# A two-layer graph kernel: the row's follow-up one slot later, more early products, other buffers, other loads and row order

## The chip, the cores and the metric

The kernel runs on one core of a Trainium2 chip. The metric is the device time of one execution in microseconds (us). A core has a matrix engine (PE), a vector engine (DVE), a scalar engine (ACT), a general engine (POOL, here used only to start transfers) and a queue engine (SP) that starts the large transfers. Each engine runs its own instructions in the order in which they are written, and waits on semaphores that others raise.

## The reference, cut to what matters

There are 8192 nodes with 128 features each, and a full 8192 x 8192 matrix `adj` in float32.

```python
# layer 0
msg = x @ W + B
sens = exp(-(1/adj - 1)**2 / (2 * 0.5 * 0.5))
x1 = layernorm(x + where(adj < 1, sens, 0) @ msg)
# layer 1 (hyperbolic): a chain of norms, tanh and artanh over each row of x1
x_tangent = logmap0(mobius_add(mobius_matvec(weight, x1), bias))
y = chain2(adj @ x_tangent)                  # again norms, tanh, relu
out = layernorm(x1 + y)
```

Both layers multiply by the whole of `adj`, 256 MB. Layer 1 needs the tangents of all rows before any row of its sum is complete, but a part of the sum over columns that are ready can be made earlier.

## The kernel before, in words

`adj` is cut into 16 x 16 blocks of 512 x 512, called pairs here, 1 MB each. Names with (i, b) mean row i of blocks and column b; a number n = 16 i + b is a slot of the first part.

**The first part** walks over all 256 slots. For a slot, SP loads the pair into one of `NA` = 7 buffers `pair`. ACT makes three passes over 128 x 2048 elements: a logarithm (L412, `logs`), an exponential (L418, `inverses`) and another exponential (L424, `exps`). DVE makes two: L605 (`halves`) and L611 (`masks`). The weights live in `NX` = 5 buffers `wt`. PE then multiplies them with the messages (L897, `layer0`), four float32 products of 512 columns, which the trace shows as eight records. When a row of 16 slots is complete, the row's follow-up, `lift`, runs spread over the next row: DVE adds (L621, `o_t`), PE turns it and multiplies by the weights (L905, L907), DVE takes statistics (L626) and goes through some twenty small steps with ACT's small ones between them, and writes the tangents `tan` of that row at step 24 (L721). DVE's step 1 (L621) stands behind `masks` of slot 0, PE's lift behind `layer0` of slot 0, and DVE's step 4 (L626) behind `halves` in slot 2.

In the same part PE makes **early products** of layer 1, also eight records each: of the pair that is loaded anyway (`own`, L924) or of one that SP loads again into `NO` = 3 buffers `other` (L937). Which, and in which slot, is settled by a planner, `early_jobs`, in numbers of its own: a slot is `SLOT` long, a product costs `PRODUCT`, PE's lift `LIFT`, and a product is placed only where PE stays less than `LAG` behind (`ROW_LAG` near the end of a row). It places none in slot 15. It places 123 products, 57 own and 66 loaded. A finished group of sums is copied out by DVE (L734) and added up in memory by POOL (L361).

**The second part** goes through the 133 pairs that are left (`LATE`), in the order of rows. The pairs of the first row of this part, and the fifth pair of each later row that has as many, are multiplied whole in float32 (L989, eight records); the other 110 are split by ACT and DVE into a part rounded to float32r and the rest (L492 and L777, each in two halves of a pair) and cost PE twelve records of 512 columns (L979 to L981). For the splitting ACT and DVE also split the tangents (L484, L770), the last row's when its lift is over. The end of a row's sum, `land`, is a chain on PE, DVE and ACT in ten and four stages that stand at fixed half slots (`LAND_VECTOR`, `LAND_SCALAR`), rows at least `LAND_APART` half slots apart. POOL stores the row's output (L393).

**The opening** loads the pair (0, 0), three small arrays, the pair (0, 1) and then x in four pieces of 1 MB, with four small arrays and the pairs (0, 2) and (0, 3) between them. PE's messages of column b need the piece with that column.

Of the kernel before, what the change touches and what calls it, by code (L numbers as in the profile page):

```python
# [12 lines left out]
NX = 5  # L13
# [15 lines left out]
SLOT, PRODUCT, LIFT, LAG, ROW_LAG = 5.55, 3.43, 2.3, 5.0, 2.0  # L29
FLUSH, TAN_SLOT = 3, 13  # L30


def early_jobs():
# [6 lines left out]
    for n in range(NB * NB):  # L40
        i, b = divmod(n, NB)
        now = max(now, n * SLOT) + PRODUCT + (LIFT if i and b == 0 else 0.0)
        if b == NB - 1 or now + PRODUCT - (n + 1) * SLOT > (ROW_LAG if b == NB - 2 else LAG):
            continue
        ready = i - 1 if b < TAN_SLOT else i
# [41 lines left out]
LATE = [(r, b) for r in range(NB) for b in range(NB) if (r, b) not in EARLY]  # L87
# [25 lines left out]
NO = 3  # L113
# [9 lines left out]
LAND_VECTOR = (4, 9, 10, 12, 14, 16, 16, 17, 20, 21)  # L123
LAND_SCALAR = (9, 12, 13, 19)


LAND_APART = 14
# [5 lines left out]
assert all(LAND_FROM[r] + LAND_TENSOR <= 2 * ROW_ENDS[r + 1] for r in range(NB - 1))  # L133
SLOTS = LAND_FROM[-1] + max(LAND_VECTOR)

# [4 lines left out]
def gnn_kernel(nc, x_cols, adj, w0, b0, w1, w1_cols, b1, eye, center, x1_dram, part_dram, out):  # L140
# [8 lines left out]
    with ExitStack() as ctx:  # L149
# [54 lines left out]
        xcol_loaded = [sem(f"xcol_loaded{i}") for i in range(4)]  # L204
# [6 lines left out]
        out_stored = sem("out_stored")  # L211
        bias_sq = sem("bias_sq")
# [89 lines left out]
        def _(sp):  # L302
# [4 lines left out]

            load(0, 0)
            for dst, src in ((w0_sb, w0), (b0_sb, b0), (b1_sb, b1)):
                sp.dma_start(dst, src).then_inc(small_loaded, 16)  # L310
            load(0, 1)
            for i in range(4):
                cols = slice(i * N // 4, (i + 1) * N // 4)
                sp.dma_start(x_col[:, cols], x_cols[:, cols]).then_inc(xcol_loaded[i], 16)
                if i == 0:
                    for dst, src in ((w1_sb, w1), (w1c_sb[:, 0:P], w1_cols), (eye_sb[:, :], eye),
                                     (center_sb[:, :], center)):
                        sp.dma_start(dst, src).then_inc(eye_loaded, 16)
                if i < 2:
                    load(0, i + 2)  # L320
# [9 lines left out]
            for n in range(4, NB * NB):  # L330
                for j, r, b in before.get(n, []):
# [6 lines left out]
            for m, (r, b) in enumerate(LATE):  # L338
# [5 lines left out]
                sp.dma_start(pair[(NB * NB + m) % NA][:, :, :], adj[r, b]).then_inc(adj_loaded[(NB * NB + m) % NA], 16)  # L344
# [3 lines left out]
        def _(pool):  # L348
# [31 lines left out]
            def load_sums(i):  # L380
                pool.dma_start(part[:, i % 2, :], part_dram[i]).then_inc(part_loaded[i % 2], 16)
# [656 lines left out]
```

## Time and profile before

| what | value |
|---|---|
| three runs, median (lowest to highest) | 1851.17 us (1849.61 to 1851.56) |
| the profiled execution's own time | 1851.06 us |
| its span in the profile | 1849.2 us |
| PE, DVE, ACT busy | 95%, 93%, 91% of the span |
| first part: DVE's L621 of the last row starts | 1440.34 us |
| second part: last stores issued | 1845.55 us |

The span goes from the first to the last recorded instruction or transfer; 1.9 us of the execution's own time lie outside of it. A matmul's record is longer than the time by which the next one follows it, so the pace of PE is read from the starts of records, and so is that of ACT and DVE. An engine that is busy nearly all the time need not set the time: it is the one that waits for nobody that does.

### The profile page before, as it was taken

The page shows a single profiled execution, that of the slowest core. Times are in us where ns is not written, and L with a number is a line of the kernel's source. Part 1 is how long each engine was busy: PE and PEld are TensorE (multiplying, and loading weights), DVE is VectorE, ACT ScalarE, POOL GpSimd, SP SyncE. Part 2 cuts the span into 40 slices and gives each one's busy share as a digit, 9 for nine tenths or more (in the row PEclk, how much of TensorE's full clock was granted, in tenths as well). Part 3 has the DMA queues.
Part 4 walks back from the last instruction along what each step waited for, and adds up shares of the span by engine and source line. Part 5 has one row for each costly group of instructions (what it writes and reads, how often), then busy time and mean ns, then how long its engine had stood idle before and what let it go on. Part 6 is the DMA issues. An engine that isn't in the chain of part 4 may idle for free.

```text
span 1849.2 us, 14879 instructions
## 1 busy us (share of the span) xinstructions
PE 1752.8 (95%) x4925; PEld 902.7 (49%) x4925; DVE 1716.4 (93%) x2225; ACT 1686.0 (91%) x1409; POOL 70.4 (4%) x120
## 2 busy tenths in 40 slices
PE   5877999999999999999999999999999999999996
PEld 3433434343444444444444444444444577767774
DVE  6999999999999999999999999999999699999998
ACT  8999999999999999999999999999998477677774
POOL 0000000000000000000000000000000000000000
PEclk8998999999999999999999999999999999999998
DMA  7555777787778886768676766656665899999993
GB/s 310 205 181 219 287 272 294 268 298 255 287 248 309 284 293 243 268 247 288 224 273 203 273 256 244 233 219 230 224 233 205 322 388 404 399 364 393 406 399 149
DMA packets 77741, 513.15 MB, mean 277 GB/s; under 512 B 9312, under 2 KB 10208, under 8 KB 18912
## 3 DMA queue, kind: packets, MB, share of 16 engines
q1 hardware_dynamic: 67104, 481.78, 69.3%
q0 software_dynamic: 10560, 30.42, 5.7%
q8 instruction: 39, 0.64, 0.1%
q14 instruction: 38, 0.31, 0.1%
HBM read 494.34 MB, written 17.83 MB: 277 GB/s over the span
## 4 chain that ended last, share of the span: by engine, by line
ACT 45%; PE 30%; DVE 15%; issue 8%; DMA 2%; SPq 0%; POOL 0%; DVEq 0%; ACTq 0%
ACT wt L412 16%; ACT wt L424 14%; ACT wt L418 14%; PE acc L897 10%; PE acc L924 5%; DVE pair_lo L777 5%; DVE wt L605 3%; PE acc L981 3%; PE acc L979 3%; PE acc L980 3%; PE acc L989 3%; DVE wt L611 2%; DMA pair<-in_adj 2%; PE acc L937 1%; DVE row L850 1%
## 5 line engine op out<-in xcount | busy, mean ns | idle before, releaser
L897 PE MATMUL acc<-wt,msg 128*128 128x512 f32 x2048 | 924.4, 600 | 65.0 <-DVE wt L611 64.9
L897 PEld LDWEIGHTS acc<-wt,msg 128*128 128x128 f32 x2048 | 387.3, 192 | 571.0 <-issue 481.4
L605 DVE SCALAR_TENSOR_TENSOR wt<-pair,wt 128x2048 f32<-128x2048 f32 x256 | 585.5, 2287 | 84.4 <-ACT wt L418 84.0
L611 DVE SCALAR_TENSOR_TENSOR wt<-pair,wt 128x2048 f32<-128x2048 f32 x256 | 584.5, 2284 | 0.0
L412 ACT ACTIVATE wt<-pair 128x2048 f32<-128x2048 f32 x256 | 485.0, 1895 | 11.0 <-DMA pair<-in_adj 9.8
L424 ACT ACTIVATE wt<-wt 128x2048 f32<-128x2048 f32 x256 | 485.1, 1895 | 1.7 <-DVE wt L605 1.7
L418 ACT ACTIVATE wt<-wt 128x2048 f32<-128x2048 f32 x256 | 484.9, 1894 | 0.0
L492 ACT ACTIVATE pair_hi<-pair 128x1024 fp32r<-128x1024 f32 x220 | 224.2, 1052 | 49.4 <-PE acc L981 47.9
L777 DVE TENSOR_TENSOR pair_lo<-pair,pair_hi 128x1024 fp32r<-128x1024 f32 x220 | 258.9, 1216 | 3.1 <-ACT pair_hi L492 1.7
L937 PE MATMUL acc<-other,tan 128*128 128x512 f32 x528 | 237.4, 592 | 0.0
L924 PE MATMUL acc<-pair,tan 128*128 128x512 f32 x456 | 205.0, 592 | 0.0
L979 PE MATMUL acc<-pair_hi,tan_hi 128*128 128x512 f32 x440 | 178.7, 406 | 2.6 <-DVE pair_lo L777 2.6
L981 PE MATMUL acc<-pair_hi,tan_lo 128*128 128x512 f32 x440 | 171.5, 390 | 0.0
L980 PE MATMUL acc<-pair_lo,tan_hi 128*128 128x512 f32 x440 | 171.3, 389 | 0.0
L937 PEld LDWEIGHTS acc<-other,tan 128*128 128x128 f32 x528 | 99.8, 190 | 122.9 <-issue 122.9
L924 PEld LDWEIGHTS acc<-pair,tan 128*128 128x128 f32 x456 | 86.3, 190 | 106.7 <-issue 106.7
L979 PEld LDWEIGHTS acc<-pair_hi,tan_hi 128*128 128x128 f32 x440 | 82.7, 188 | 24.0 <-issue 5.5
L980 PEld LDWEIGHTS acc<-pair_lo,tan_hi 128*128 128x128 f32 x440 | 82.7, 188 | 19.6 <-issue 3.3
L981 PEld LDWEIGHTS acc<-pair_hi,tan_lo 128*128 128x128 f32 x440 | 82.6, 188 | 17.4
L989 PE MATMUL acc<-pair,tan 128*128 128x512 f32 x184 | 81.5, 592 | 0.0
L361 POOL DMA_DIRECT2D early_sums<-part x36 | 26.4, 733 | 944.8 <-DVE part L734 944.5
L989 PEld LDWEIGHTS acc<-pair,tan 128*128 128x128 f32 x184 | 34.7, 190 | 37.9 <-issue 36.9
(143 smaller groups left out, 649.3 us busy)
## 6 DMA issues: line engine op xcount, KB each, us to landing
pair<-in_adj SPq DMA_DIRECT2D x389, 1024.0 KB, 5.1
other<-in_adj SPq DMA_DIRECT2D x66, 1024.0 KB, 6.9
early_sums<-part POOLq DMA_DIRECT2D x36, 256.0 KB, 4.2
tan<-in_x_cols SPq DMA_DIRECT2D x4, 1024.0 KB, 13.5
x_in<-in_x_cols POOLq DMA_DIRECT2D x16, 256.0 KB, 3.6
x_rows<-row POOLq DMA_DIRECT2D x16, 256.0 KB, 5.6
x_in<-x_rows POOLq DMA_DIRECT2D x16, 256.0 KB, 6.4
part<-early_sums POOLq DMA_DIRECT2D x16, 256.0 KB, 7.2
```

Of the source, the lines that this page charges most:

```text
L412: nc.scalar.activation(wt[n % NX][:, :, :], pair[n % NA][:, :, :], ACT.Ln, bias=TINY_R).then_inc(ln_ready, 1)
L418: nc.scalar.activation(wt[n % NX][:, :, :], wt[n % NX][:, :, :], ACT.Exp, scale=-2.0).then_inc(inv_ready, 1)
L424: nc.scalar.activation(wt[n % NX][:, :, :], wt[n % NX][:, :, :], ACT.Exp, bias=-2.0, scale=4.0).then_inc(e_ready, 1)
L605: v.scalar_tensor_tensor(buf, pair[n % NA][:, :, :], 0.5, buf, ALU.subtract, ALU.mult).then_inc(z_ready, 1)
L611: v.scalar_tensor_tensor(buf, pair[n % NA][:, :, :], 1.0, buf, ALU.is_lt, ALU.mult).then_inc(w_ready, 1)
L777: v.tensor_tensor(pair_lo[j % NS][:, HALVES[u], :], pair[(NB * NB + m) % NA][:, HALVES[u], :], pair_hi[j % NS][:, HALVES[u], :].bitcast(f3 ...
L897: last = mm(acc0[odd][:, :], msg[:, b, t, :], wt[(i * NB + b) % NX][:, t, :], start=(b == 0 and t == 0), stop=(b == NB - 1 and t == T - 1))
L924: mm(acc1[i % 2][:, :], tan[:, b, t, :], pair[(i * NB + b) % NA][:, t, :], start=(b == OWN[i][0] and t == 0), stop=(b == OWN[i][-1] and t ...
L937: last = mm(sums[:, :], tan[:, c, t, :], other[j % NO][:, t, :], start=(n == taken[0][0] and t == 0), stop=(n == taken[-1][0] and t == T - 1))
L979: mm(acc, hi, pair_h, start=(b == row[0] and t == 0), stop=False)
L980: mm(acc, hi, pair_l, start=False, stop=False)
L981: last = mm(acc, lo, pair_h, start=False, stop=(b == row[-1] and t == T - 1))
```

## The change

- The follow-up of a row is moved one slot later from row 2 on (`behind`), on ACT, DVE and PE.
- The planner counts a lift of 1.8 where it counted 2.3, allows a lag of 4.5 where it allowed 5.0, and of 5 where it allowed 2.0 near the row's end; it may use slot 15; groups are copied out two slots behind their last product (`FLUSH`) where it was three. It places 129 products, 48 own and 81 loaded, and 127 pairs are left, 21 whole and 106 split.
- `NX` is 6 and `NO` is 4.
- x comes in five pieces, the first two of half the size, and three of them between later pairs.
- The second part takes the rows in the order `ROWS`. Its first row, 14, has 7 pairs left, where the first row before, row 0, had 9.
- The landings are 16 half slots apart, with some stages up to two half slots later. The last row's output is stored by SP.

```diff
-NX = 5
+NX = 6
-SLOT, PRODUCT, LIFT, LAG, ROW_LAG = 5.55, 3.43, 2.3, 5.0, 2.0
-FLUSH, TAN_SLOT = 3, 13
+SLOT, PRODUCT, LIFT, LAG, ROW_LAG = 5.55, 3.43, 1.8, 4.5, 5
+FLUSH, TAN_SLOT = 2, 13
+def behind(i):
+    return 1 if i >= 2 else 0
-        now = max(now, n * SLOT) + PRODUCT + (LIFT if i and b == 0 else 0.0)
-        if b == NB - 1 or now + PRODUCT - (n + 1) * SLOT > (ROW_LAG if b == NB - 2 else LAG):
+        now = max(now, n * SLOT) + PRODUCT + (LIFT if i and b == behind(i) else 0.0)
+        if b == NB - 1 and not behind(i + 1):
             continue
-        ready = i - 1 if b < TAN_SLOT else i
+        if now + PRODUCT - (n + 1) * SLOT > (ROW_LAG if b >= NB - 2 else LAG):
+            continue
+        ready = i - 1 if b < TAN_SLOT + behind(i) else i
...
+ROWS = (14, 1, 2, 3, 4, 7, 11, 5, 13, 9, 15, 6, 12, 10, 0, 8)
+LATE = [(i, b) for i, r in enumerate(ROWS) for b in range(NB) if (r, b) not in EARLY]
...
-NO = 3
+NO = 4
...
-LAND_VECTOR = (4, 9, 10, 12, 14, 16, 16, 17, 20, 21)
-LAND_SCALAR = (9, 12, 13, 19)
-LAND_APART = 14
+LAND_VECTOR = (4, 9, 10, 12, 14, 16, 16, 17, 22, 22)
+LAND_SCALAR = (9, 13, 13, 20)
+LAND_APART = 16
...
+X_PIECES = (0, 2, 4, 8, 12, 16)
+X_AHEAD = {4: 2, 6: 3, 8: 4}
...
+            columns(0)
             load(0, 1)
...
+            load(0, 2)
+            for dst, src in ((w1_sb, w1), (w1c_sb[:, 0:P], w1_cols), (eye_sb[:, :], eye), (center_sb[:, :], center)):
+                sp.dma_start(dst, src).then_inc(eye_loaded, 16)
+            columns(1)
+            load(0, 3)
...
             for n in range(4, NB * NB):
+                if n in X_AHEAD:
+                    columns(X_AHEAD[n])
...
+            sp.wait_ge(y_ready, NB)
+            sp.dma_start(out_blocks[ROWS[NB - 1]], row[:, :, :]).then_inc(last_stored, 16)
...
-                if i > 0:
-                    lift(i - 1, b)
+                if i > 0 and b >= behind(i):
+                    lift(i - 1, b - behind(i))
...
-                            lift(i - 1, 2 * b)
+                            lift(i - 1, 2 * (b - behind(i)))
...
-                            lift(i - 1, 2 * b + 1)
+                            lift(i - 1, 2 * (b - behind(i)) + 1)
...
-                    if not first and b == 0:
+                    if not first and b == behind(i):
```

First place: PE, the change from row 2 to row 3. An entry `x4` of a layer 0 line (`wt,msg`) is one slot; `other,tan` and `pair,tan` with x4 are one early product; `turned` and `mx_ps` are the lift. Before:

```order
L897 MATMUL acc_0<-wt,msg 128x512 x16
L937 MATMUL acc<-other,tan 128x512 x4
L897 MATMUL acc_0<-wt,msg 128x512 x8
L897 MATMUL acc_1<-wt,msg 128x512 x4
L905 MATMUL turned<-eye_sb,o_t 128x128 x4
L907 MATMUL mx_ps<-w1c_sb,o_t 128x129 x4
L924 MATMUL acc_1<-pair,tan 128x512 x4
```

The same place now:

```order
L918 MATMUL acc_1<-wt,msg 128x512 x12
L958 MATMUL acc<-other,tan 128x512 x4
L918 MATMUL acc_1<-wt,msg 128x512 x4
L958 MATMUL acc_0<-other,tan 128x512 x4
L918 MATMUL acc_0<-wt,msg 128x512 x4
L945 MATMUL acc_0<-pair,tan 128x512 x4
L918 MATMUL acc_0<-wt,msg 128x512 x4
L926 MATMUL turned<-eye_sb,o_t 128x128 x4
L928 MATMUL mx_ps<-w1c_sb,o_t 128x129 x4
```

Before, slots 14, 15 and 0 hold no product ahead of the lift; now slots 14, 15 and 0 hold one each, and slot 1 of layer 0 stands ahead of the lift too. Three row ends are like this one (rows 2, 3 and 11); three more (rows 4, 10 and 13) have products in slots 15 and 0 but not in slot 14.

Second place: SP, the opening. `tan` is where x is loaded to. Before:

```order
L306 DMA pair0<-in_adj 128x2048
L310 DMA mx<-in_w0 128x128
L310 DMA mx<-in_b0 128x128
L310 DMA mx<-in_b1 128x128
L306 DMA pair1<-in_adj 128x2048
L314 DMA tan<-in_x_cols 128x2048
L318 DMA mx<-in_w1 128x128
L318 DMA w1c_sb<-in_w1_cols 128x128
L318 DMA eye_sb<-in_eye 128x128
L318 DMA center_sb<-in_center 128x128
L306 DMA pair2<-in_adj 128x2048
```

Now:

```order
L319 DMA pair0<-in_adj 128x2048
L328 DMA mx<-in_w0 128x128
L328 DMA mx<-in_b0 128x128
L328 DMA mx<-in_b1 128x128
L324 DMA tan<-in_x_cols 128x1024
L319 DMA pair1<-in_adj 128x2048
L319 DMA pair2<-in_adj 128x2048
L333 DMA mx<-in_w1 128x128
L333 DMA w1c_sb<-in_w1_cols 128x128
L333 DMA eye_sb<-in_eye 128x128
L333 DMA center_sb<-in_center 128x128
L324 DMA tan<-in_x_cols 128x1024
```

The third pair has 2752 KB ahead of it where it had 3520 KB, and the second pair has half a megabyte more than before.

Third place: PE, where the second part begins. Before:

```order
L924 MATMUL acc_1<-pair,tan 128x512 x4
L897 MATMUL acc_1<-wt,msg 128x512 x8
L989 MATMUL acc_0<-pair,tan 128x512 x4
L905 MATMUL turned<-eye_sb,o_t 128x128 x4
L907 MATMUL mx_ps<-w1c_sb,o_t 128x129 x4
L989 MATMUL acc_0<-pair,tan 128x512 x32
L979 MATMUL acc_1<-pair_hi,tan_hi 128x512
```

Now:

```order
L945 MATMUL acc_1<-pair,tan 128x512 x4
L918 MATMUL acc_1<-wt,msg 128x512 x4
L1010 MATMUL acc_0<-pair,tan 128x512 x4
L926 MATMUL turned<-eye_sb,o_t 128x128 x4
L928 MATMUL mx_ps<-w1c_sb,o_t 128x129 x4
L1010 MATMUL acc_0<-pair,tan 128x512 x24
L1000 MATMUL acc_1<-pair_hi,tan_hi 128x512
```

Seven whole products stand ahead of the first split one, where there were nine. The last of them is that of column 15 in both.

## Rows read from the trace of the kernel before

**Rows 1.** The page: span, and busy time of the engines.
```profile
span 1849.2 us, 14879 instructions
PE 1752.8 (95%) x4925; PEld 902.7 (49%) x4925; DVE 1716.4 (93%) x2225; ACT 1686.0 (91%) x1409; POOL 70.4 (4%) x120
```

**Rows 2.** Windows: bounds, length, busy us of each engine, clock, DMA share, GB/s.
```profile
1200.00:1400.00 200.00, 198.94 (x481) 89.06 (x481) 186.87 (x208) 198.68 (x144) 6.01 (x9) 1.00 0.62 223
...
1500.00:1800.00 300.00, 296.33 (x1245) 228.68 (x1244) 290.81 (x573) 215.71 (x317) 18.90 (x35) 1.00 0.99 395
```

**Rows 3.** Timeline of ACT: start, length, line, operation, wait before it.
```profile
1135.56 0.21 ACT L450 ACTIVATE s<-s 128x4 f32<-128x4 f32 x1 [0.16 <-DVE s L701]
...
1224.02 0.20 ACT L450 ACTIVATE s<-s 128x4 f32<-128x4 f32 x1 [0.16 <-DVE s L701]
...
1411.46 1.89 ACT L412 ACTIVATE wt<-pair 128x2048 f32<-128x2048 f32 x1
1413.26 1.89 ACT L418 ACTIVATE wt<-wt 128x2048 f32<-128x2048 f32 x1
```

**Rows 4.** Timeline of PE in the last row of the first part.
```profile
1352.87 3.70 PE L897 MATMUL acc<-wt,msg 128*128 128x512 f32 x8 [1.00 <-DVE wt L611]
1356.40 0.60 PE L905 MATMUL turned<-eye_sb,o_t 128*128 128x128 f32 x4
1356.84 1.06 PE L907 MATMUL mx_ps<-w1c_sb,o_t 128*128 128x129 f32 x8
...
1440.14 3.60 PE L989 MATMUL acc<-pair,tan 128*128 128x512 f32 x8
```

**Rows 5.** Waits of ACT and of PE between 112 and 1445 us.
```profile
ACT wt L412 <- DMA pair<-in_adj: 1.5, 2, 0.9
ACT wt L412 <- PE acc L897: 1.2, 3, 0.8
...
PE acc L897 <- DVE wt L611: 45.6, 40, 2.5
```

**Rows 6.** Timeline of DVE at the start of that last row.
```profile
1352.73 0.68 DVE L621 TENSOR_TENSOR o_t<-acc,x_in 128x512 f32<-128x512 f32 x1
...
1361.33 0.89 DVE L626 BATCH_NORM_STATS2 stats<-turned 128x6 f32<-128x128 f32 x4
```

**Rows 7.** Timeline of ACT in the opening, and the window of it.
```profile
5.76 1.91 ACT L412 ACTIVATE wt<-pair 128x2048 f32<-128x2048 f32 x1 [3.74 <-DMA pair<-in_adj]
...
10.03 1.89 ACT L412 ACTIVATE wt<-pair 128x2048 f32<-128x2048 f32 x1
...
15.00 1.91 ACT L412 ACTIVATE wt<-pair 128x2048 f32<-128x2048 f32 x1 [3.07 <-DMA pair<-in_adj]
...
27.42 1.92 ACT L412 ACTIVATE wt<-pair 128x2048 f32<-128x2048 f32 x1 [1.51 <-DMA pair<-in_adj]
...
0.00:46.00 46.00, 25.75 (x87) 15.78 (x88) 28.70 (x31) 36.88 (x25) 0.88 (x5) 0.89 0.80 312
```

**Rows 8.** Timeline of PE and DVE in the second part.
```profile
1784.44 0.39 PE L979 MATMUL acc<-pair_hi,tan_hi 128*128 128x512 f32 x1
...
1785.12 0.39 PE L979 MATMUL acc<-pair_hi,tan_hi 128*128 128x512 f32 x1
...
1808.56 2.35 DVE L777 TENSOR_TENSOR pair_lo<-pair,pair_hi 128x1024 fp32r<-128x1024 f32 x2
```

**Rows 9.** Timeline of DVE and PE where the second part begins.
```profile
1440.34 0.69 DVE L621 TENSOR_TENSOR o_t<-acc,x_in 128x512 f32<-128x512 f32 x1 [8.29 <-PE acc L897]
...
1444.90 27.63 PE L989 MATMUL acc<-pair,tan 128*128 128x512 f32 x64
...
1462.37 0.69 DVE L721 TENSOR_TENSOR tan<-mx,sq 128x512 f32<-128x512 f32 x1
```

**Rows 10.** Timeline of DVE and POOL at the end.
```profile
1844.14 1.11 DVE L850 TENSOR_SCALAR row<-row,moments,s 128x128 f32<-128x128 f32 x4
...
1845.55 0.55 POOL L393 DMA_DIRECT2D out_y<-row  x1 [8.61 <-DVE row L850]
```

More of the change, by code:

```diff
@@ L85 @@
 LOADED = [n for n, (g, _, _) in JOBS.items() if g is not None]
-LATE = [(r, b) for r in range(NB) for b in range(NB) if (r, b) not in EARLY]
+ROWS = (14, 1, 2, 3, 4, 7, 11, 5, 13, 9, 15, 6, 12, 10, 0, 8)
+LATE = [(i, b) for i, r in enumerate(ROWS) for b in range(NB) if (r, b) not in EARLY]
 def accumulator(g):
@@ L132 @@
 LAND_TENSOR = 2
-assert all(LAND_FROM[r] + LAND_TENSOR <= 2 * ROW_ENDS[r + 1] for r in range(NB - 1))
 SLOTS = LAND_FROM[-1] + max(LAND_VECTOR)
+X_PIECES = (0, 2, 4, 8, 12, 16)
+X_AHEAD = {4: 2, 6: 3, 8: 4}
 PRE_LINKS = 8
@@ L203, in gnn_kernel @@
         eye_loaded = sem("eye_loaded")
-        xcol_loaded = [sem(f"xcol_loaded{i}") for i in range(4)]
+        xcol_loaded = [sem(f"xcol_loaded{i}") for i in range(len(X_PIECES) - 1)]
         adj_loaded = [sem(f"adj_loaded{i}") for i in range(NA)]
@@ L211, in gnn_kernel @@
         out_stored = sem("out_stored")
+        last_stored = sem("last_stored")
         bias_sq = sem("bias_sq")
@@ L306, in load, with columns @@
                 sp.dma_start(pair[k][:, :, :], adj[i, b]).then_inc(adj_loaded[k], 16)
+            def columns(i):
+                cols = slice(X_PIECES[i] * BLK, X_PIECES[i + 1] * BLK)
+                sp.dma_start(x_col[:, cols], x_cols[:, cols]).then_inc(xcol_loaded[i], 16)
             load(0, 0)
@@ L310, in _ @@
                 sp.dma_start(dst, src).then_inc(small_loaded, 16)
+            columns(0)
             load(0, 1)
[L312 to L320, printed above, removed]
+            load(0, 2)
[3 more added lines that the diff above has]
+            load(0, 3)
             def freed(n):
@@ L343, in _ @@
                     sp.wait_ge(sem_, value)
-                sp.dma_start(pair[(NB * NB + m) % NA][:, :, :], adj[r, b]).then_inc(adj_loaded[(NB * NB + m) % NA], 16)
+                sp.dma_start(pair[(NB * NB + m) % NA][:, :, :], adj[ROWS[r], b]).then_inc(adj_loaded[(NB * NB + m) % NA], 16)
+            sp.wait_ge(y_ready, NB)
+            sp.dma_start(out_blocks[ROWS[NB - 1]], row[:, :, :]).then_inc(last_stored, 16)
+            sp.wait_ge(last_stored, 16)
         @block.gpsimd
@@ L376, in _ @@
                     store_x1(n // NB - 1)
-            pool.dma_start(x_in[:, :, :], x1_dram[0]).then_inc(y_xin_loaded, 16)
+            pool.dma_start(x_in[:, :, :], x1_dram[ROWS[0]]).then_inc(y_xin_loaded, 16)
             pool.wait_ge(part_stored, len(FLUSHES) * 16)
             def load_sums(i):
-                pool.dma_start(part[:, i % 2, :], part_dram[i]).then_inc(part_loaded[i % 2], 16)
+                pool.dma_start(part[:, i % 2, :], part_dram[ROWS[i]]).then_inc(part_loaded[i % 2], 16)
             load_sums(0)
@@ L390, in _ @@
                     pool.wait_ge(y_sum_ready, i + 1)
-                    pool.dma_start(x_in[:, :, :], x1_dram[i + 1]).then_inc(y_xin_loaded, 16)
-                pool.wait_ge(y_ready, i + 1)
-                pool.dma_start(out_blocks[i], row[:, :, :]).then_inc(out_stored, 16)
-            pool.wait_ge(out_stored, NB * 16)
+                    pool.dma_start(x_in[:, :, :], x1_dram[ROWS[i + 1]]).then_inc(y_xin_loaded, 16)
+                if i + 1 < NB:
+                    pool.wait_ge(y_ready, i + 1)
+                    pool.dma_start(out_blocks[ROWS[i]], row[:, :, :]).then_inc(out_stored, 16)
+            pool.wait_ge(out_stored, (NB - 1) * 16)
         @block.scalar
@@ L880, in messages @@
             def messages(b):
-                if b % 4 == 0:
-                    pe.wait_ge(xcol_loaded[b // 4], 16)
+                if b in X_PIECES:
+                    pe.wait_ge(xcol_loaded[X_PIECES.index(b)], 16)
                 if b >= 2:
```

## The prediction

> **What bounds the kernel now.** I read the page first: PE, DVE and ACT are busy 95, 93 and 91% of a span of 1849.2 us [rows 1], so no engine can be named from the shares alone. The windows part the run in two [rows 2]: in the first part (1200 to 1400 us) ACT and PE are busy 198.7 and 198.9 of 200 us and DMA 0.62 of the time; in the second (1500 to 1800) PE is busy 296.3 of 300, DMA 0.99 of the time, and ACT only 215.7.
>
> First part: ACT's passes follow each other at 1.80 us (1411.46 to 1413.26) [rows 3], three a slot, so 16 slots are 86.4 us. The same small step of ACT comes back after 88.46 us (1135.56 to 1224.02) [rows 3], with a wait of 0.16 us at it. So a row costs 88.46 us, of which 2.06 are ACT's small steps and that wait, and **ACT is the bound**. PE's row is read from its last one, where it runs without a pause from 1352.87 to 1440.14: 87.27 us [rows 4] for 16 slots and 9 early products, 25 blocks, and the lift. Eight records of 3.70 us where others have 3.60 [rows 4] give 0.10 for a start after a pause. The lift is 0.44 us from 1356.40 to 1356.84 for four records, and twice that for the eight behind them, 1.33 us in all, so a block is (87.27 - 0.10 - 1.33) / 25 = 3.43 us. PE has 1.2 us to spare in a row with 9 products, and lacks 2.2 in one with 10. The waits bear this out: between 112 and 1445 us PE waits 45.6 us for DVE's weights, ACT waits 1.5 us for loads and 1.2 us for PE to free a weight buffer [rows 5].
>
> Second part: **PE is the bound**, at 3.43 us for a whole pair, and 12 records for a split one: three records take 0.68 us (1784.44 to 1785.12), so 2.72 us [rows 8].
>
> **The opening.** ACT waits 3.07 us for the third pair (at 15.00) and 1.51 us for the fifth (at 27.42), and nothing for the second (10.03) [rows 7]. The third pair now has 768 KB fewer ahead of it; at the 312 GB/s of the window [rows 7] that is 2.5 us sooner. The fifth has 2 MB fewer ahead, more than its 1.51 us. Against this the second pair has 0.52 MB more ahead, 1.7 us at that rate, part of which was slack: I put 0.2 us of new wait there, and 0.6 left of the third pair's. Gain 2.5 + 1.5 - 0.2 = **-3.8 us**; bounds -2.3 (the second pair's slack was nothing) and -4.6 (both waits gone). ACT has no other wait there, so what it gains moves all later rows.
>
> By the Trainium skill ("DMA: Bandwidth & Descriptors", the anatomy of one DMA), a transfer costs a fixed 2 us beside its bytes, which speaks against cutting 1 MB in two halves; the page fits this for transfers that GpSimd issues. The trace moves 312 GB/s here with transfers queued one behind another, so the fixed part is hidden for most of them; were it paid once more in full, the sum would be 2 us higher.
>
> **The rows of the first part.** DVE's L626 waits for PE's lift. Before, it came 8.46 us after PE could start on the row's slot 0 (1352.87 to 1361.33) [rows 4, 6], and PE's lift was over at 1356.84 + 1.06 = 1357.90: 3.4 us to spare. Now both are a slot later, but in rows 3, 4 and 12 PE has products of slots 14, 15 and 0 ahead of it. Counted from PE's start on slot 14: PE needs 0.1, 7 blocks of 3.43 and 1.5 to the end of the lift, 25.6 us; DVE comes after three slots of 5.40 and 8.46, at 24.7. So DVE waits 0.9 us there, and up to 1.2 more since DVE ends its lift one slot later, comes into slot 13 late and then makes slots 14 to 0 in less than 5.40. The small steps of ACT hang on this chain with only hundredths to spare (ACT waited 0.16 us for it in a plain row [rows 3]), so ACT loses it. I take 1.8 us for each of three row ends. At three more (products in 15 and 0 only) the same count gives 18.8 against 19.3: 0.4 each for unevenness. Sum +6.6; bounds 0 (DVE's slack takes it) and +9 (2.1 and 0.9).
>
> The sixth weight buffer removes ACT's 1.2 us for PE [rows 5]. Loads: 81 instead of 66, and pairs of them in adjacent slots 26 instead of 15. ACT's 1.5 us of waits for loads [rows 5] over 15 such places are 0.1 each: +1.1 us. The copies of sums (43 for 36, on DVE) lie beside its waits for ACT. The rows so give 6.6 - 1.2 + 1.1 = **+6.5 us**.
>
> **The end of the first part.** PE sets it, since row 15 has 9 products and PE runs through: from the weights of the row's slot 0 it takes 87.27 us [rows 4]. Before, PE started on time. Now slots 12, 13 and 15 of row 14 have products: four blocks from the start of slot 12 are 13.8 us against 10.8, so PE is 3.0 late at slot 14, 3.0 + 3.43 - 5.4 = 1.0 at slot 15, and 1.0 + 6.87 - 5.4 = 2.5 at slot 0, against 0.1 before. That is +2.4; with DVE's faster slots at the row's end, as above, up to 1.4 more. I take **+3.5**.
>
> **The second part.** Six pairs go: two whole, 2 x 3.43, and four split, 4 x 2.72, **-17.8 us**. The last tangents were there 1462.37 + 0.69 - 1440.34 = 22.7 us after L621 began [rows 9]. Before, 8 products and the lift (28.8 us) stood ahead of the product that needs them; now 6 and the lift, 6 x 3.43 + 1.33 = 21.9. PE so waits 0.8, and a little for the first split half: **+0.9**. Where PE's cover is gone there, each further us of the lift's chain would be one of the end. The order of rows changes how landings lie to the pairs, not PE's work: 0, bounds +-2.
>
> **The end.** From the end of DVE's last pass, 1844.14 + 1.11, to the span's end are 3.9 us, issued by POOL 0.3 after it [rows 10]. The last landing stands 6 half slots behind the last pair in both; the row before it has seven stages left then, where it had eight. SP as issuer instead of POOL isn't in this trace for a store; bounds +1 and -1.5. I take **-0.6**.
>
> **Sum.** -3.8 + 6.5 + 3.5 - 17.8 + 0.9 - 0.6 = -11.3 us. The profiled execution took 1851.06 us (its span and 1.9 around it), 0.1 below the median of the runs, so 1839.8 us.
>
> **The rivals.**
> 1. The lift's delay costs nothing: DVE waits for ACT in most slots and makes it up before ACT's small steps. For it: PE and DVE both have waits in the rows. Against: the 0.16 us at ACT's step. Then 1839.8 - 6.6 = 1833.2.
> 2. DVE becomes the bound of the second part. It is busy 290.8 of 300 us, close to PE's 296.3 [rows 2]. Its part of a split pair is two passes of about 1.15 us (two in 2.35 [rows 8]), so four pairs fewer take only 9.2 us from it, not 17.8: 1848.4. Against: PE's whole pairs, which cost DVE nothing, still stand in each row.
> 3. Slower than before: the loads. Where two loads for early products stand in adjacent slots, the pair behind them in SP's queue lands late, and ACT has no reserve. The longest such wait was 0.9 us [rows 5]; if all 26 places cost this, 23.4 in place of 2.6, the time is 1860.6. It decides from 16 of the 26 places on. Against: at 15 places before it came twice, and DMA was only 0.62 busy [rows 2].
> 4. The planner's products don't fit, and PE carries its lag through all rows. PE's blocks of rows 2 to 15 are 224 slots and 128 products, 1208 us, and 14 lifts 18.6, against 14 x 88.46 = 1238: it fits in sum, so this can't hold; it is in the forecast as the end term only.
>
> **How the numbers follow.** Forecast 0.60, rival 1 0.17, rival 2 0.15, rival 3 0.04, other things 0.04. The forecast's own range is 1836 to 1844. The range of 1832.5 to 1847 takes in rival 1 and part of 2 and leaves out about 0.15. A time within 0.2% (3.7 us) of the one before can't be told from no change with these runs. Faster by more (below 1847.4): the forecast, rival 1 and half of rival 2, 0.91; within it 0.04; slower 0.05.
>
> **What would show it.** Opening: ACT's waits at its third and fifth logarithm sum to 0.6 us or so, and the first part's rows all begin some 4 us sooner. Rows: distances of DVE's `o_t` between rows are 88.5, but 90 to 91 around rows 3, 4 and 12, with DVE's statistics line waiting for PE. The first part ends near 1446 instead of 1440. Second part: PE busy as before, and 17 us shorter. I would be wrong if ACT's waits for loads sum to over 5 us, if PE waits for DVE's split halves by more than 5 us in the second part, or if the first part ends before 1441.

## The result, and the profile after

The changed kernel takes 1840.47 us (median of 5 runs, 1838.08 to 1841.12); the kernel before took 1850.12 us beside it (1849.53 to 1851.56, 5 runs). The ratio is 0.9942, with a 95% interval from 0.9929 to 0.9955: about 0.6% faster (the two medians above are 9.65 us, 0.52%, apart). The forecast was 1839.8 us, in a range from 1832.5 to 1847.

The page of the changed kernel, its first lines (as in [rows 1]), and its chain of waits by engine:

```profile
span 1838.6 us, 14866 instructions
PE 1752.9 (95%) x4909; PEld 899.3 (49%) x4909; DVE 1710.8 (93%) x2224; ACT 1676.9 (91%) x1401; POOL 75.7 (4%) x126
...
PE 37%; DVE 32%; ACT 22%; issue 6%; DMA 3%; SPq 0%; DVEq 0%; ACTq 0%
```

The shares of the span look as before. The difference is only in the stretches. The opening (answers to [rows 7]):

```profile
5.77 1.91 ACT L433 ACTIVATE wt<-pair 128x2048 f32<-128x2048 f32 x1 [3.75 <-DMA pair<-in_adj]
...
8.24 1.89 ACT L439 ACTIVATE wt<-wt 128x2048 f32<-128x2048 f32 x1
10.27 1.91 ACT L433 ACTIVATE wt<-pair 128x2048 f32<-128x2048 f32 x1
12.89 1.91 ACT L433 ACTIVATE wt<-pair 128x2048 f32<-128x2048 f32 x1 [0.71 <-DMA pair<-in_adj]
```

The wait for the third pair is 0.71 us where it was 3.07, and that for the fifth is gone. The second pair comes 0.2 us late: ACT starts on it 2.03 us after the pass before, where its pace is 1.80 (a pause as short as this isn't listed as a wait). DVE's `o_t` marks the ends of the rows, in one line for the first part and in one for the second. The view gives its first and its last start:

```profile
L642 DVE TENSOR_TENSOR o_t<-acc,x_in x16: 683/684/691, 107.5 to 1449.7; 128x512 f32<-128x512 f32 x16
L818 DVE TENSOR_TENSOR o_t<-acc,part x16: 657/683/685, 1478.1 to 1824.6; 128x512 f32<-128x512 f32 x16
```

Row 0 ends 3.7 us sooner than before (107.5 against 111.2), and the first part ends 9.3 us later (1449.7 against 1440.3 [rows 9]). So the rows and their end cost 13.0 us. What ACT and DVE waited for in the rows (engine, line, whom for: us in all, times, longest; [rows 5] before):

```profile
ACT wt L433 <- DMA pair<-in_adj: 7.2, 12, 1.9
ACT wt L445 <- DVE wt L626: 2.7, 1, 2.7
ACT s L457 <- DVE s L679: 2.4, 5, 0.7
ACT s L471 <- DVE s L722: 1.9, 12, 0.2
ACT s L462 <- DVE s L688: 0.9, 2, 0.5
...
DVE stats L647 <- PE mx_ps L928: 6.8, 5, 1.9
```

The wait for PE to free a weight buffer isn't there any more. DVE waits for PE's lift (L928) at five places. ACT's waits for loads went from 1.5 to 7.2 us. From one `o_t` to the next it was 88.3 to 89.5 us before in rows 1 to 14; now it is 90.6 and 90.8 in rows 3 and 4 and 90.2, 89.8 and 90.4 in rows 11 to 13 (row 1, 93.8, has the one slot more). The second part and the end (answers to [rows 9] and [rows 10]; the second row is PE's product with the last tangents, the last two are DVE's last pass and the store):

```profile
1449.66 0.69 DVE L642 TENSOR_TENSOR o_t<-acc,x_in 128x512 f32<-128x512 f32 x1 [11.04 <-PE acc L918]
...
1472.53 3.67 PE L1010 MATMUL acc<-pair,tan 128*128 128x512 f32 x8 [0.97 <-DVE tan L742]
...
1835.05 1.11 DVE L871 TENSOR_SCALAR row<-row,moments,s 128x128 f32<-128x128 f32 x4
...
1836.20 0.35 SPq L363 DMA_DIRECT2D out_y<-row  x1
```

From 1449.66 to the span's end at 1838.6 are 388.9 us, where they were 408.9 before (1440.34 to 1849.2): 19.9 us less. A window of the first part and one of the second (columns as in [rows 2]):

```profile
1200.00:1400.00 200.00, 197.43 (x477) 87.97 (x476) 187.91 (x206) 199.04 (x145) 6.90 (x10) 1.00 0.66 236
1500.00:1800.00 300.00, 298.60 (x1251) 229.22 (x1250) 294.61 (x594) 213.34 (x323) 20.44 (x38) 1.00 1.00 395
```

PE is busy 298.6 of 300 us in the second, where it was 296.3: it waits less there, and bounds this part still.

The sum by stretches is -3.7 + 13.0 - 19.9 = -10.6 us, the difference of the two spans. All stretches of the changed kernel are read from this one profile; the experiments below have five more of kernels with nearly the same first part, and in these it ends at 1446.5 to 1448.3 us, so the 13.0 is at the upper end of what such a profile shows.

### The profile page after: what moved, and what is told of

It reads as the page before. It is cut to its first block, busy times and chain, and to the rows that moved or that the text cites. A ratio compares the mean times of both kernels' runs of the same rounds, so it can differ in the third digit from the quotient of the medians.

```text
span 1838.6 us, 14866 instructions
## 1 busy us (share of the span) xinstructions
PE 1752.9 (95%) x4909; PEld 899.3 (49%) x4909; DVE 1710.8 (93%) x2224; ACT 1676.9 (91%) x1401; POOL 75.7 (4%) x126
## 4 chain that ended last, share of the span: by engine, by line
PE 37%; DVE 32%; ACT 22%; issue 6%; DMA 3%; SPq 0%; DVEq 0%; ACTq 0%
PE acc L918 22%; DVE pair_lo L798 12%; ACT wt L439 9%; PE acc L958 8%; ACT wt L445 7%; PE acc L945 6%; DVE wt L632 5%; DVE wt L626 5%; ACT wt L433 4%; DMA pair<-in_adj 3%; DVE row L851 1%; DVE row L871 1%; DVE stats L857 1%; ACT pair_hi L513 1%; DVE s L822 1%
## 5 line engine op out<-in xcount | busy, mean ns | idle before, releaser
L958 PE MATMUL acc<-other,tan 128*128 128x512 f32 x648 | 291.3, 592 | 0.0
L798 DVE TENSOR_TENSOR pair_lo<-pair,pair_hi 128x1024 fp32r<-128x1024 f32 x212 | 250.3, 1216 | 1.1
L513 ACT ACTIVATE pair_hi<-pair 128x1024 fp32r<-128x1024 f32 x212 | 211.7, 1050 | 23.2 <-PE acc L1002 21.7
L958 PEld LDWEIGHTS acc<-other,tan 128*128 128x128 f32 x648 | 122.8, 190 | 153.1 <-issue 153.1
L1000 PE MATMUL acc<-pair_hi,tan_hi 128*128 128x512 f32 x424 | 171.3, 404 | 1.4 <-DVE pair_lo L798 1.4
L945 PE MATMUL acc<-pair,tan 128*128 128x512 f32 x384 | 172.6, 592 | 0.0
L1002 PE MATMUL acc<-pair_hi,tan_lo 128*128 128x512 f32 x424 | 165.3, 390 | 0.0
L1001 PE MATMUL acc<-pair_lo,tan_hi 128*128 128x512 f32 x424 | 165.1, 389 | 0.0
L945 PEld LDWEIGHTS acc<-pair,tan 128*128 128x128 f32 x384 | 72.9, 190 | 91.4 <-issue 91.1
L1002 PEld LDWEIGHTS acc<-pair_hi,tan_lo 128*128 128x128 f32 x424 | 79.6, 188 | 16.9
L1010 PE MATMUL acc<-pair,tan 128*128 128x512 f32 x168 | 74.9, 592 | 1.0 <-DVE tan L742 1.0
L381 POOL DMA_DIRECT2D early_sums<-part x43 | 32.3, 752 | 854.0 <-DVE part L755 808.4
L1010 PEld LDWEIGHTS acc<-pair,tan 128*128 128x128 f32 x168 | 31.4, 190 | 35.2 <-issue 34.3
```

The costliest lines, as they stand in the source:

```text
L798: v.tensor_tensor(pair_lo[j % NS][:, HALVES[u], :], pair[(NB * NB + m) % NA][:, HALVES[u], :], pair_hi[j % NS][:, HALVES[u], :].bitcast(f3 ...
L945: mm(acc1[i % 2][:, :], tan[:, b, t, :], pair[(i * NB + b) % NA][:, t, :], start=(b == OWN[i][0] and t == 0), stop=(b == OWN[i][-1] and t ...
L958: last = mm(sums[:, :], tan[:, c, t, :], other[j % NO][:, t, :], start=(n == taken[0][0] and t == 0), stop=(n == taken[-1][0] and t == T - 1))
L1000: mm(acc, hi, pair_h, start=(b == row[0] and t == 0), stop=False)
L1001: mm(acc, hi, pair_l, start=False, stop=False)
L1002: last = mm(acc, lo, pair_h, start=False, stop=(b == row[-1] and t == T - 1))
```

## The experiments

The theory after the result: ACT bounds the rows; PE, late at the row's end, holds it up in two ways, through the lift and through the pair buffers it frees late; PE bounds the second part. A ratio is always to the kernel before, measured beside it. "The changed kernel" took 1840.47 us, and 1839.54 when run once more (below).

### The opening alone, on the kernel before

```diff
+X_PIECES = (0, 2, 4, 8, 12, 16)
+X_AHEAD = {4: 2, 6: 3, 8: 4}
+            columns(0)
             load(0, 1)
+            load(0, 2)
...
```

> The kernel before with the new opening alone: x in five pieces, the first two of half size, three of them between later pairs; nothing else. Theory: the opening's gain in the changed kernel is this and nothing else, and it moves every later row by the same amount, because ACT bounds the rows: ACT's waits for the third and fifth pair fall from 4.6 us to about 0.7, the first part ends at 1436.5 instead of 1440.3, the time is 3.8 us shorter (about 1847). Rival: the gain is given back later (the row ends are set by PE in the last row, or loads): less than 2 us.

1846.66 us, 0.9979 (0.9971 to 0.9988). The rows' marks:

```profile
L628 DVE TENSOR_TENSOR o_t<-acc,x_in x16: 681/684/692, 107.6 to 1436.0; 128x512 f32<-128x512 f32 x16
```

Row 0 ends 3.6 us sooner and the first part 4.4 us sooner, and 4.0 us are in the time. The opening's term holds, and nothing of it is given back.

### Where ACT's waits for loads come from: the order of loads

```diff
-                for j, r, b in before.get(n, []):
-                    ...
                 if n >= NA:
                     freed(n)
                 load(n // NB, n % NB)
+                for j, r, b in before.get(n, []):
+                    ...
```

> The changed kernel, with the loads of one slot in the other order: the pair of layer 0 first, the pair of an early product behind it. Theory (ACT's waits for loads, 7.2 us over 12 places in the rows, come because PE, late at the row's end, frees the pair buffers late): the waits stay at 6 to 8 us and the time within 1 us of the changed kernel's 1840.5. Rival (the waits come from the 81 extra loads standing ahead in the queue and sharing its rate): the waits fall below 3 us and the time by 4 us, to about 1836.5.

1839.48 us, 0.9943 (0.9930 to 0.9955), and the waits:

```profile
ACT wt L433 <- DMA pair<-in_adj: 7.8, 11, 2.0
```

No change. The order of the two loads of a slot isn't what makes the pairs late. Their number, and what the transfers take from each other by running side by side, are as before in this kernel, so it says nothing of that.

### Pair buffers freed by DVE

```diff
             def freed(n):
-                sp.wait_ge(l0_done, n - NA + 2)
+                i, b = divmod(n - NA, NB)
+                if b in OWN[i]:
+                    sp.wait_ge(l0_done, n - NA + 2)
+                else:
+                    sp.wait_ge(w_ready, n - NA + 1)
```

> The changed kernel, but SP reloads a pair buffer as soon as DVE's second pass over it is over, where PE has no own product on it; only for pairs with an own product does it wait for PE as before. Theory (late PE frees buffers late): ACT's waits for loads in the rows fall from 7.2 us to under 3; the waits for the lift at the row ends stay (3.3 us); the time falls by 2 to 4 us, to about 1837.5. If the time of the first part is set by PE in sum by now, the waits fall but the time hardly does (under 1 us). Rival (traffic): the waits stay at 7 us, no change of time.

1835.16 us, 0.9918 (0.9904 to 0.9932): 4.4 to 5.3 us less than the changed kernel, more than the theory had said. Its waits in the rows, and its marks:

```profile
ACT s L461 <- DVE s L683: 3.5, 5, 1.3
...
ACT wt L437 <- DMA pair<-in_adj: 1.5, 3, 0.5
```

```profile
L646 DVE TENSOR_TENSOR o_t<-acc,x_in x16: 684/684/691, 107.6 to 1444.4; 128x512 f32<-128x512 f32 x16
```

The waits for loads are back at 1.5 us, and the first part ends at 1444.4 instead of 1449.7. The waits for the lift's small steps stayed. So most of the rows' cost were buffers that PE gave back late: 4.4 to 5.3 us in the time. One such place in the changed kernel, row by row (PE's layer 0, SP's load, a transfer of POOL's, how long the load took, ACT's wait):

```profile
1183.87 7.03 PE L918 MATMUL acc<-wt,msg 128*128 128x512 f32 x16
1190.74 0.60 PE L926 MATMUL turned<-eye_sb,o_t 128*128 128x128 f32 x4
```

```profile
1187.50 0.33 SPq L319 DMA_DIRECT2D pair<-in_adj  x1
```

```profile
1185.95 0.88 POOL L381 DMA_DIRECT2D early_sums<-part  x1 [53.30 <-DVE part L755]
```

```profile
pair<-in_adj SPq DMA_DIRECT2D x1, 1024.0 KB, 6.9
```

```profile
1194.40 1.91 ACT L433 ACTIVATE wt<-pair 128x2048 f32<-128x2048 f32 x1 [1.87 <-DMA pair<-in_adj]
```

PE's first slot there ends 3.43 us after 1183.87 by the starts and 3.60 by the record, at 1187.47; SP issues at 1187.50, and ACT starts 6.90 us later on what comes. SP had waited for PE. But the transfer was slow as well: it took 6.9 us, where the median of the rows' 237 pair loads is 4.9, and POOL had issued a copy of sums 1.55 us before it. At 4.9 us it would have landed in time. So it is at ten of the 12 waits: the load took 5.9 to 8.2 us from issue to landing and ran beside a copy of sums, a row's store or another load; at the other two it took 4.8. Both late issue and shared transfers are then in these waits. What shows that the late issue is the part to mend are two kernels: this one, where the waits go although the median load takes 6.0 us, and the next, where they double with the median load still at 4.9 us. How much fewer transfers would have given wasn't tested.

### The lift ahead of layer 0

```diff
-                    layer0(i, b, odd, first)
-                    if not first and b == behind(i):
-                        ...
-                        lift(i - 1)
+                    if not first and b == behind(i) and i >= 2:
+                        lift(i - 1)
+                    layer0(i, b, odd, first)
```

> The changed kernel, but from row 2 on PE's lift stands ahead of layer 0 of slot 1 instead of behind it, so it comes 3.4 us sooner for DVE. Theory: DVE's wait at its statistics (6.8 us over 5 places) and ACT's waits for DVE's small steps (3.3 us) go. But PE is as late as before and frees pair buffers as late, and ACT, no longer held up by the lift, meets these loads sooner: ACT's waits for loads rise from 7.2 us to about 10, and the time stays within 1.5 us of 1840.5. Rival (the lift's lateness is a cost of its own): the time falls by 3 us or more, to 1837.5.

1843.70 us, 0.9965 (0.9953 to 0.9978), 3.2 us slower than the changed kernel (4.2 than its repeat):

```profile
ACT wt L433 <- DMA pair<-in_adj: 14.7, 12, 3.1
...
ACT s L471 <- DVE s L722: 2.4, 15, 0.2
```

Both sides were wrong in the time. The waits for the lift are gone, on DVE altogether. But the lift now stands between slot 0 and slot 1 and delays the end of slot 1's layer 0 by its own 1.33 us, and by more where it waits for `o_t`; by this PE frees the buffers, and ACT's waits for loads doubled, to 14.7 us, where 10 had been expected.

### Both together

The two edits above in one kernel.

> Both edits together: pair buffers reloaded after DVE's second pass, and PE's lift ahead of layer 0 of slot 1. Theory: the lift ahead by itself made the time 3.5 us longer, only because it made PE free the pair buffers later still; with the buffers freed by DVE that cost is gone, and the waits for the lift (7.0 us on DVE, 4.4 us of it seen at ACT) are gone too: 3 to 4 us less than the kernel with early freeing alone, about 1831.5. Rival: PE's own lateness at the end of the first part sets the time, so whatever ACT gains in the rows is waited for there: no gain over 1835.2.

1832.75 us, 0.9905 (0.9892 to 0.9919), 2.4 us less than with the buffers alone; the theory had said 3 to 4, the rival none. With the buffers freed by DVE, the same edit that cost 3.2 us gains 2.4. The distances from one `o_t` to the next tell where (us, from the profiles):

| row | before | changed | its repeat | freed by DVE | both |
|---|---|---|---|---|---|
| 3 | 88.4 | 90.6 | 91.0 | 90.4 | 90.3 |
| 4 | 88.5 | 90.8 | 89.8 | 90.4 | 90.4 |
| 9 | 88.5 | 88.4 | 88.8 | 89.0 | 88.5 |
| 11 | 88.5 | 90.2 | 89.2 | 88.9 | 88.5 |
| 12 | 88.5 | 89.8 | 89.4 | 89.8 | 88.4 |
| 13 | 89.5 | 90.4 | 89.1 | 88.4 | 88.5 |

Rows 9, 11 and 12 gain 2.4 us. Rows 3 and 4 gain nothing: the waits for the lift are gone there too, but ACT now waits 1.8 us in each for a load, 3.6 in all where it was 1.5:

```profile
ACT wt L437 <- DMA pair<-in_adj: 3.6, 2, 1.8
```

These two loads go into buffers with an own product in slot 0, which SP still reloads only behind PE's layer 0 of slot 1, and that comes later with the lift ahead of it. So 2.4 us is what the edit gives net of this, not all that the lift's lateness costs.

### One early product fewer

Both edits, and the planner stops at slot 254.

```diff
     for n in range(NB * NB):
+        if n >= 254:
+            break
         i, b = divmod(n, NB)
```

> The same two edits, and no early product in slot 254 (128 early products instead of 129, 128 pairs left). Theory: PE sets the time at the end of the first part as well as in the second, so a product there costs 3.43 us on the path, and as a split pair of the second part only 2.72; 0.7 us less, and up to 1 us more since PE's wait for the last tangents (1.0 us) is a matter of cover: about 1 us less than without the cut, 1830.5. Rival: the first part is set by ACT's rows, and PE only carries what is behind it: then the cut costs 2.7 us.

1831.51 us, 0.9897 (0.9882 to 0.9912). 1.2 us less than with the product, by the medians; 1 was expected, and the rival had 2.7 more. In the profiles the first part ends at 1438.9 instead of 1442.7, 3.7 us sooner, and the rest is 1.7 longer. So PE is on the path at the end of the first part: a product there costs about its 3.43 us. That it costs less later is so too, though the 1.7 is less than the 2.72 of a split pair, and why wasn't looked into.

### The planner and the lift's place undone

```diff
-SLOT, PRODUCT, LIFT, LAG, ROW_LAG = 5.55, 3.43, 1.8, 4.5, 5
-FLUSH, TAN_SLOT = 2, 13
+SLOT, PRODUCT, LIFT, LAG, ROW_LAG = 5.55, 3.43, 2.3, 5.0, 2.0
+FLUSH, TAN_SLOT = 3, 13
 def behind(i):
-    return 1 if i >= 2 else 0
+    return 0
```

> The changed kernel with the planner's old numbers and the lift back at slot 0 (123 early products, 133 pairs left), everything else of the change kept. Theory: what is left is the opening (-4.0, as measured by itself), the sixth weight buffer (-1.2), the last store on SP (-1) and the new spacing of landings (0 to -1): about 1844. The planner and the later lift together are then worth only some 4 us: 6 pairs fewer give -17 to -19 in the second part, and 13 to 15 are paid in the first. Rival: the rows' cost of 13 us isn't the planner's but comes with the fourth loaded buffer or another part: then this kernel's first part ends after 1440 and its time is above 1848.

1845.43 us, 0.9972 (0.9961 to 0.9983), 1.4 above the expectation. The marks, and PE's wait for the last tangents:

```profile
L642 DVE TENSOR_TENSOR o_t<-acc,x_in x16: 682/684/692, 107.5 to 1435.8; 128x512 f32<-128x512 f32 x16
```

```profile
PE acc L1010 <- DVE tan L742: 4.4, 1, 4.4
```

The first part ends at 1435.8, as with the opening alone: the rows' cost is the planner's and the lift's, and the rival (the fourth loaded buffer) falls. The planner and the lift together are worth 5 us in this setting (1840.47 against 1845.43), though six pairs fewer to split and multiply take 17.8. The wait of 4.4 us was not in the expectation: row 14 has only 6 pairs left in this plan, and PE's cover for the lift is one pair short. And the wait isn't all of it. Behind it the eight records of the next product take 5.37 us instead of 3.60, and the granted clock is 0.50 there:

```profile
1458.66 5.37 PE L1010 MATMUL acc<-pair,tan 128*128 128x512 f32 x8 [4.40 <-DVE tan L742]
```

```profile
1460.00:1462.00 2.00, 2.00 (x4) 0.91 (x3) 2.00 (x4) 2.00 (x4) 0.00 (x0) 0.50 0.09 35
```

Wait and slow records are 6.2 us, where the changed kernel has 1.0. So the 5 us are mostly worth of cover at this one place. By an estimate from these rows the plan before, with row 0 and its 9 pairs first, would take 6.2 us less and 2.1 more for three whole products in place of split ones, about 1841.3, within 1 us of the changed kernel; this kernel was not run.

### The last store on POOL

```diff
-                if i + 1 < NB:
+                if True:
                     pool.wait_ge(y_ready, i + 1)
                     pool.dma_start(out_blocks[ROWS[i]], row[:, :, :]).then_inc(out_stored, 16)
-            sp.wait_ge(y_ready, NB)
-            sp.dma_start(out_blocks[ROWS[NB - 1]], row[:, :, :]).then_inc(last_stored, 16)
```

> The changed kernel with the last row's output stored by POOL as before. Theory: from the end of DVE's last pass to the span's end 3.9 us instead of 2.4, and the time 1.5 us longer, 1842.0. Rival: the shorter end comes from the landings' spacing, not from the issuer: then the time is the same within 0.5 us.

1839.36 us, 0.9944 (0.9931 to 0.9956): in the time it can't be told from the changed kernel, and the theory's 1842.0 didn't come. The end of the profile, with a span of 1837.2 us:

```profile
1832.16 1.12 DVE L868 TENSOR_SCALAR row<-row,moments,s 128x128 f32<-128x128 f32 x4
1833.57 0.54 POOL L411 DMA_DIRECT2D out_y<-row  x1 [8.90 <-DVE row L868]
```

From the end of DVE's pass, 1833.28, to the span's end are 3.9 us with POOL, as before the change (1845.25 to 1849.2), and 2.4 with SP (1836.16 to 1838.6). The step is as expected, 1.5 us. The time doesn't show it, since the first part of this profile ended at 1446.5 and not at 1449.7. What the edit is worth in the time stays open: the first part's end differs by more than 1.5 us from one profile to the next.

### The changed kernel again, and two of its parts

> The changed kernel again, word for word, beside the three below. Theory: 1840.5 within 1.5 us, by the same two sums (first part ends at 1446 to 1450 us, second part and end 389 us); how much ACT's waits for loads differ from the 7.2 us of its first profile tells how far a single profile of the rows can be trusted.

1839.54 us, 0.9943 (0.9930 to 0.9955). In this profile ACT waited 5.9 us for loads, and the first part ended at 1447.8. Over the profiles of kernels that have the rows of the changed one this wait was 5.2, 5.9, 6.4, 7.2 and 7.8 us; in those with the plan before 0.8, 1.3 and 1.5, with early freeing alone 1.5, and with both edits 3.6 and 3.7 (the two places in rows 3 and 4). So the step from 1.5 is real, and its size is good to 1.3 us or so. ACT's waits at the lift's small steps are less steady: 5.2 us in the first profile, 2.6 in this one, 3.8, 4.2 and 4.8 in the other three:

```profile
ACT s L457 <- DVE s L679: 1.5, 3, 0.8
ACT s L471 <- DVE s L722: 0.6, 4, 0.2
ACT s L462 <- DVE s L688: 0.5, 1, 0.5
```

The rows of the second part in order:

```diff
-ROWS = (14, 1, 2, 3, 4, 7, 11, 5, 13, 9, 15, 6, 12, 10, 0, 8)
+ROWS = tuple(range(16))
```

> The changed kernel with the second part's rows in the order 0, 1, 2, ..., 15. Row 0 then comes first; it has 6 pairs left, so 5 products and the lift (18.5 us) stand ahead of the product that needs the last tangents, which come 22.7 us after the row's end. Theory: the order's worth is the cover it gives there, 7 pairs in place of 6: PE waits 4.2 us instead of 1.0, and the time is 3 us longer. Rival: the order is worth more by the way landings lie to pairs (PE's other waits in the second part grow by over 2 us too): 5 us or more longer.

1843.43 us, 0.9964 (0.9952 to 0.9977), 3.9 longer than the same kernel beside it. PE waited 4.4 us for the last tangents, where the theory had said 4.2. The theory left out what comes behind the wait:

```profile
1470.82 5.93 PE L1010 MATMUL acc<-pair,tan 128*128 128x512 f32 x8 [4.38 <-DVE tan L742]
```

```profile
1471.00:1475.00 4.00, 4.00 (x5) 1.64 (x6) 4.00 (x6) 4.00 (x5) 0.00 (x0) 0.50 0.43 170
```

The granted clock is 0.50, the lower of its two levels (1.2 and 2.4 GHz), and the eight records take 5.93 us instead of 3.60. In the changed kernel, with a wait of 0.97 us at this place, it stays at 1.00. Wait and slow records are 3.4 + 2.3 = 5.7 us more, and one whole product that is now a split pair gives 0.7 back, which fits the second part by the profiles: 394.2 us (1447.98 to 1842.2) against 388.8 (1447.76 to 1836.6). The end behind PE's last product is the same, 15.6 us in both (1826.6 to 1842.2, and 1821.0 to 1836.6), and so are PE's other waits, 3.6 us: the rival, that the landings cost more, falls. So the order's worth is the cover at the first row, and its price is more than the wait. That the medians are 3.9 us apart, where this sum gives 5, is within what the first part's end varies by.

Five weight buffers:

```diff
-NX = 6
+NX = 5
```

> The changed kernel with five weight buffers instead of six. Theory: PE is up to 7 us late at the row ends, and with five buffers ACT's first pass needs the slot three back to be multiplied; so ACT waits for PE again (1.2 us before the change, 2 us or so with the later PE), and the time is 1 to 2 us longer. Rival: the pair buffers bind first, ACT waits for loads at the same places, and the sixth buffer is worth nothing: within 0.5 us of the changed kernel.

1839.03 us, 0.9942 (0.9928 to 0.9955): no difference, and the rival is right in the time. But not by its reason:

```profile
ACT wt L433 <- PE acc L918: 3.8, 6, 1.1
ACT wt L433 <- DMA pair<-in_adj: 3.4, 5, 1.2
```

ACT does wait for PE, 3.8 us, and waits for loads 3.4 instead of 5.9. Held up sooner by the one, it meets less of the other. That both are PE's lateness, in two currencies, is the reading of these two rows; no run parts them.

### Other numbers of the planner

Both edits, with these numbers, and nothing from slot 253 on; 127 early products and 129 pairs left.

```diff
-SLOT, PRODUCT, LIFT, LAG, ROW_LAG = 5.55, 3.43, 1.8, 4.5, 5
+SLOT, PRODUCT, LIFT, LAG, ROW_LAG = 5.58, 3.43, 1.8, 3.5, 5
+        if n >= 253:
+            break
```

> Early freeing and the lift ahead of layer 0, with other numbers of the planner: slot 5.58 for 5.55, lag 3.5 for 4.5, nothing from slot 253 on; 127 early products, 129 pairs left. Theory: in the kernel with both edits and the cut the rows run at ACT's 88.45 us from row 6 on, and only rows 3 to 5 are 0.9 to 1.9 us longer; products that stand less close to the row ends there take 2 to 4 us off the first part, against 0 to 1 us for one more pair left: 1828 to 1829, less than any kernel so far. Rival: what is taken off the first part is paid in the second (2.7 us a pair), no gain over 1831.5.

1828.34 us, 0.9882 (0.9868 to 0.9895), 12 us less than the changed kernel and 22 less than the one before. The marks:

```profile
L648 DVE TENSOR_TENSOR o_t<-acc,x_in x16: 680/683/690, 108.2 to 1433.0; 128x512 f32<-128x512 f32 x16
L824 DVE TENSOR_TENSOR o_t<-acc,part x16: 679/682/692, 1461.4 to 1812.6; 128x512 f32<-128x512 f32 x16
```

The first part ends 16.7 us sooner than in the changed kernel, with two early products fewer, and ACT waits for no load in the rows. The two pairs more are paid in the second part, with 5 us (1433.0 to the span's end at 1826.6 are 393.6, against 388.9). Beside the kernel with the cut, 1831.51, the first part ends 6.0 us sooner, where 2 to 4 had been expected, 3.9 of them in rows 3 and 4 (88.5 and 88.4 us now), and the rest is 2.5 longer; the rival so falls.

## Why the prediction was right

The time was forecast to 0.7 us. The change was forecast at -11.3 us and measured at -9.7 by the medians and -10.6 by the spans; the forecast started from 1851.06, and the kernel before took 1850.12 this time. What bounds each part was right, and so were most of the places of gain and cost. But two of the terms were wrong by some 4 us each, with opposite signs, so part of the 0.7 is luck.

1. **The opening, -3.8.** Measured -3.7 in the profile and -4.0 in the time with the opening alone. Step by step as forecast, with 0.71 us left of the third pair's wait (0.6) and 0.23 for the second (0.2). By the Trainium skill ("DMA: Bandwidth & Descriptors", the anatomy of one DMA) a transfer has a fixed part of 2 us, fitted there for transfers that GpSimd issues; these are SP's. The 4.0 us measured, of 4.6 possible, leave no room for it once more.
2. **The lift's delay, +6.6.** The place and the reason were right: DVE waits for PE's lift, in five places with up to 1.9 us and 6.8 in all. Rows 3, 4 and 12 have 1.9, 1.7 and 1.9 (1.8 each was forecast); of the three small places only row 11 has a wait, of 1.0, and row 7 has one of 0.4 that wasn't foreseen. But only a part reaches ACT: rival 1, that DVE makes it up, was half right. ACT's waits at the small steps (L457, L462, L471) are 5.2 us, and those of a plain plan 2.6 (L450 in the kernel before); the difference is 2.6, and in the other profiles of such rows 0 to 2.2. The experiment with both edits gives 2.4 net, with two loads in the way. The step that failed is "so ACT loses it": I counted DVE's wait almost in full. The term was at least 4 us too large.
3. **The loads, +1.1, in the row term.** Measured +5.7 (1.5 to 7.2; 3.7 to 6.3 over the five profiles), and 4.4 to 5.3 in the time of the experiment that removes it. The step that failed is the price from adjacent loads: what the experiments show is that PE, which runs later at the row ends, gives a pair buffer back later; the loads' order within a slot isn't it, and transfers that run side by side make ten of the 12 loads slow, so that a lateness that a load of 4.9 us would still have made good becomes a wait. I had PE's lateness in the sum for the last row only. Rival 4 had asked whether PE carries its lag through the rows, and was put aside because PE's work fits in the sum; in the sum it does, but a late PE costs ACT on the way, through the buffers. The mark I had set for being wrong, waits for loads above 5 us, was reached; the other two, PE's waits for split halves above 5 us and a first part that ends before 1441, were not.
4. **The sixth weight buffer, -1.2.** ACT's wait for PE's multiplication of weights went, as forecast, but five buffers cost nothing. The gain was taken back by the loads.
5. **The rows in all, +6.5.** From row 0's to row 14's `o_t`, and one slot of 5.40 off for its new place, it is 1250.4 against 1241.6 us: +8.8. The waits named above give 2.6 + 5.7 - 1.2 = 7.1; 1.7 us are not named. In the five other profiles of such kernels the same stretch costs 6.0 to 8.1, so the sum of the rows was forecast better than this one profile says, by two errors that cancel.
6. **The end of the first part, +3.5.** Measured: 13.0 - 8.8 = +4.2. PE runs through the last row as forecast, and ACT, done with its last pass, waits 13.5 us for it, where it waited 10.8.
7. **The second part, -17.8 + 0.9.** PE's wait for the last tangents is 0.97 us, as forecast. The sentence that each further us of the lift's chain would be one of the end was too mild: where the wait is 4.4 us, the slow clock behind it adds 1.8 to 2.3. From `o_t` to PE's last product it is 373.0 us against 391.9, -18.9, so 2.0 more than the sum of -16.9. In this stretch PE waited 3.6 us for DVE before (2.6 for split halves, 1.0 for a landing) and, beside the 0.97, 1.4 now (for split halves). Rival 2 went the other way: DVE is busier in the window (294.6 of 300) and holds PE up less.
8. **The end, -0.6.** 16.0 us from the last record of PE's last product to the span's end, against 17.0: -1.0. The store itself gives 1.5 of it.

Terms 2 to 6 were forecast at +10.0 and are +13.0; terms 7 and 8 at -17.5 and -19.9. The sum held because the errors on either side of the first part's end were of one size, not because each was small: that is luck. The first part was forecast to end near 1446.5 (1440.3 - 3.8 + 10.0) and ended at 1449.7.

## What to carry to other kernels

Where one engine bounds by pace and another is nearly as full, it isn't enough that the second's work fits in the sum: each buffer whose release hangs on it turns its lateness into waits of the first, so look which buffers it must really release (here most didn't need PE, and that one edit gave 4 to 5 us). An edit that makes one wait shorter can lengthen another that has the same cause; lift and buffers had to be changed together, by themselves they gave -5 and +3, together -8. At the seam between two parts bounded by the same engine, compare what a piece of work costs on either side of it. And keep a matrix engine covered there: a wait of 4.4 us cost about 6, since its clock was at half right behind it.

## What the runs showed of the hardware

A store of 256 KB at the end of the program took 3.9 us from the end of the pass that wrote its data to the span's end when POOL issued it (in three profiles), and 2.4 to 2.5 when SP did. The start behind the pass was 0.3 us with POOL and near nothing with SP (1836.16 to 1836.20); from the issue to the landing are 2.3 us with POOL and 2.0 with SP, and from the landing to the span's end 1.4 and 0.4. In the opening, x in a piece of half the size ahead of two pairs moved 335 GB/s in the first 46 us, where it had been 312 (the loads also stand in another order): cutting a transfer in two cost nothing that could be seen while others were queued behind it.

TensorE's granted clock was 1.00 before a wait of 4.4 us in the second part's beginning and 0.50 behind it, in two kernels, and the eight records of the product behind it took 5.93 and 5.37 us instead of 3.60. Behind waits of about 1 us at the same place the clock stayed at 1.00.
